# Token fusion, attention and a routed feed-forward layer on one core: odd heads' keys copied by VectorE, row transposes later, two more blocks multiplied in split form, and the first stage reordered

## The chip, the cores and the metric

One core of a Trainium2 chip runs the whole program in one launch. The metric is device time in microseconds (us) of that core, median over runs. The profile is one execution of the same program, recorded by the hardware. Engines are named as TensorE (PE in the rows; its weight loads are PEld), VectorE (DVE), ScalarE (ACT), GpSimd (POOL) and SyncE (SP, which here only issues DMAs).

## What is computed

```python
# x: 16 images 3x96x96, txt: 16 x 77 x 256; 114 tokens of 256 numbers an image
patches = 36 patches of 16x16x3 an image                 # 768 numbers each
z = layernorm(layernorm(patches)*g1+b1 @ W_proj + b_proj)*g2+b2
h = concat([cls, z]) + pos_emb ; h = concat([h, txt])    # 114 rows an image
h = h + attention(layernorm(h))                          # 16 heads of 16, causal, softmax, w_proj
# feed-forward, 8 experts of 256 -> 1024 -> 256, each token goes to one
p = softmax(layernorm(h) @ gate_w); e = argmax(p)
h = h + p[e] * (gelu(x @ w1[e] + b1[e]) @ w2[e] + b2[e])
```

## The kernel before, in words

Each engine has its own program, written out by hand, and runs it in order; semaphores order the engines against each other. An engine that waits holds up all that stands behind the wait in its own program. There are four stages.

**Patches.** The 96 rows (16 images x 6 patch rows) are the partitions. For each of the 6 patch columns `w`, VectorE takes mean and variance (`patch_stats`), GpSimd makes 1/sigma, VectorE normalises (`patch_norm`), TensorE transposes six 96x128 pieces (`patch_T`, L824) into two PSUM banks, `2*(w%2)` and the next, and ScalarE evicts them with scale and bias (`patch_evict`, L635). The banks are reused by the column after next. A tile `t` is then multiplied (`patch_mm`, L834, six passes; tile `t` needs columns `2u` and `2u+1`, `u = t % 3`) into bank 4 or 5, and VectorE does the second layer norm in `tile_stats` and `tile_rows`. Between the products TensorE transposes the attention weights (`weight_T`). `keep_awake(n)` issues n dummy matmuls of 114x456 (L815). GpSimd adds `ln2_b` to the position rows (`add_ln2_b`, L521). SyncE moves the finished rows to `rows`, each image in its own column.

**Attention.** 17 steps, `attention(s)`, one image each, software-pipelined: in step `s` the engines work on entry `f = s` (scores and softmax), `n = s+1` (projections), `m = s+2` (transposes of the normalised rows, `norm_T`, L887), `b = s-1` (output projection, residual) and `r = s-2` (router logits). Heads are in four groups `g` of four; a group's scores lie in bank `2+g`. VectorE takes the largest of each row (`largest`, L1458) and subtracts it into `probs` (`subtract_largest`, L1465), ScalarE does exp over the whole group (`exponentiate`, L732), TensorE transposes (`probs_T`, L967), and ScalarE copies out groups 0, 1 and 3 (`copy_pT`, L726) while VectorE copies group 2 (L1546). Then TensorE sums and weighs the values (L1043, L1050). `k_pair` holds the keys twice, once with the odd heads zeroed and once with the even heads zeroed (`copy_k(n, 0)`, `copy_k(n, 1)`, both on ScalarE, L682). Groups 2 and 3 get their causal mask by ScalarE's `write_mask` (L670), groups 0 and 1 by a TensorE matmul (`mask`, L907).

**Routing** is spread over steps 14 to 16 and the start of the feed-forward stage. After 13 images the first `EARLY` = 4 blocks of 128 tokens are filled, and the last 18 once all images are known (`late_ranks`, `tell`, `read_tokens`, `read_weights`, `tag`).

**Feed-forward.** 22 blocks of 128 tokens. GpSimd gathers a block (L565) when the block four before it is finished and scatters results (L573). TensorE transposes it (`block_T`, L1064), `hidden` (L1079) makes 8 x 128 hidden numbers, ScalarE does gelu (L782), and the second product has two forms. `down_whole` (L1104) multiplies in float32: 8 matmuls of 128x256, each recorded as two. `down` (L1091) multiplies split operands: VectorE's `split_act` (L1594, L1596) and `lower_w2` (L1602) and ScalarE's `upper_w2` (L772) make an upper and a lower part in float32r, and 24 matmuls add three products. Before the change blocks 0 to 3 and the last are whole and all others split. VectorE's order in a turn `k` of the loop is `split_act(k)`, `lower_w2(k)` twice, `copy_block(k+2)` (L1581), `finish_block(k-1)` (L1612 adds the bias, L1615 weighs and adds the residual).

Of the kernel before, what the change touches and what calls it, by code (L numbers as in the profile page):

```python
# [15 lines left out]
ALU = mybir.AluOpType  # L16
# [24 lines left out]
def fusion_program(nc, x, txt, ln1_g, ln1_b, w_patch, b_patch, ln2_g, ln2_b, cls_token, pos_emb,  # L41
# [25 lines left out]
    RING = 4  # L67
    PIECES = 3
# [16 lines left out]
    with ExitStack() as ctx:  # L85
# [187 lines left out]
        px_Tcopied = sem("px_Tcopied")  # L273
        pz_ps = sem("pz_ps")
# [22 lines left out]
        k_copied = sem("k_copied")  # L297
        v_ps = sem("v_ps")
# [51 lines left out]
        y_biased = sem("y_biased")  # L350
# [15 lines left out]
        def attention_steps(eng, step):  # L366
# [5 lines left out]
            for s in range(B - LN1_AHEAD, B + 1):  # L372
                step(s, s % 2)

# [12 lines left out]
        def _(sp):  # L387
# [22 lines left out]
            sp.wait_ge(cls_done, 1)  # L410
            sp.dma_start(rows[0:1, :, :], cls_pos[:, 0:1, :].to_broadcast([1, B, E])).then_inc(ld_txt, 16)
# [9 lines left out]
            for t in range(TILES):  # L421
                place_tile(t)
            for a in range(2):
                sp.wait_ge(ld_rows[a], ROW_LOADS)
# [36 lines left out]
        def _(pool):  # L461
# [137 lines left out]
            pool.wait_ge(to_row_done, 1)  # L599
            store_block(0)  # L600
# [3 lines left out]
            load_block(RING)  # L604
            for k in range(1, NBLK):
# [10 lines left out]
        def _(act):  # L616
# [13 lines left out]
            def patch_evict(w):  # L630
                par = w % 2
                act.wait_ge(px_T, w + 1)
                for c in range(PC):
                    src = bank[2 * par + c // 3][:, (c % 3) * R:(c % 3 + 1) * R]
# [6 lines left out]
            for w in range(G):  # L641
# [31 lines left out]
            def copy_q(n):  # L673
# [3 lines left out]
                act.activation(q_sb, A[:, 0:EC * T].rearrange("p (c t) -> p c t", c=EC), ACT.Copy)\  # L677
# [20 lines left out]
            copy_k(0, 1)  # L698
            copy_v(0, 0)
            copy_xnT(1, 1)  # L700
# [18 lines left out]
            def attention(s, par):  # L719
# [9 lines left out]

                def exponentiate(g):  # L730
                    act.wait_ge(shifted, NG * f + g + 1)
                    act.activation(probs[:, g, :, :], probs[:, g, :, :], ACT.Exp, scale=float(DK) ** -0.5)\  # L732
                       .then_inc(exp_done, 1)
# [6 lines left out]
                if f is not None:  # L740
                    exponentiate(0)
# [10 lines left out]
                if n is not None:  # L752
# [5 lines left out]
                    copy_k(n, 1)  # L758
# [16 lines left out]
            def expert(k, par, split=True):  # L775
# [11 lines left out]
                if split:  # L787
                    act.wait_ge(y_ps, k)
                    upper_w2(k, e)

            expert(0, 0, split=False)
            copy_x2T(B - 1)
            expert(1, 1, split=False)
            exp_logits(1, FIRST, B)
            expert(2, 0, split=False)
            expert(3, 1, split=False)
# [947 lines left out]
```

## Time and profile before

| | |
|---|---|
| median of 3 runs | 371.19 us (370.25 to 372.44) |
| profiled execution, its own time | 371.99 us |
| span of its trace | 369.8 us, clock 0.981 |
| busy: PE, DVE, ACT, POOL | 342.7 (93%), 279.7 (76%), 208.5 (56%), 110.2 (30%) us |
| patches up to the first scores | 0 to 45.8 us |
| attention steps 0 to 16 | 45.8 to 207.8 us, 9.5 us a step in the middle |
| feed-forward | 207.8 to 369.8 us |

The profiled execution took 2.2 us more than its span, and 0.8 us more than the median. Times in rows are us from the start of the span; "idle before" is time in which the engine had nothing to run, and behind the arrow stands what ended it.

### The profile page before, as it was taken

To read this page: it belongs to the slowest core of one execution; us is meant where nothing else is said; L and a number is where in the kernel's file an instruction comes from. 1 tells how busy PE (TensorE), PEld (TensorE's weight loads), DVE (VectorE), ACT (ScalarE), POOL (GpSimd) and SP (SyncE) were. 2 spreads that over 40 slices of the span, in tenths; PEclk is the share of its full clock that TensorE was granted. 3 is DMA by queue.
4 is the path that set the end of the run, shared out by engine and by line. 5 is a ranking of instruction groups with operands and counts; after the bars stand their busy time and mean duration, and the time that the engine had idled before them with its cause. 6 is when DMAs were issued, how large, how long until landed. Compare 5 with 4: busy or idle time off the path is not lost.

```text
span 369.8 us, 9699 instructions
## 1 busy us (share of the span) xinstructions
PE 342.7 (93%) x3318; PEld 301.5 (82%) x3318; DVE 279.7 (76%) x570; ACT 208.5 (56%) x502; POOL 110.2 (30%) x192
## 2 busy tenths in 40 slices
PE   4989989999999999999988899999999999999991
PEld 2667777887888888888865699999999999999991
DVE  1866778999999989998897547357887878877860
ACT  1571466666666667666662353355756657656540
POOL 5452612222222222222000502404325234234221
PEclk9989999999999999999996999999999999999997
DMA  7471069920000000000005597747557466573000
GB/s 189 152 229 61 23 194 352 349 81 26 27 28 25 25 25 25 25 25 27 27 28 194 171 358 283 291 143 250 201 178 266 173 221 235 167 246 92 30 4 0
DMA packets 24350, 50.35 MB, mean 136 GB/s; under 512 B 2130, under 2 KB 14587, under 8 KB 24195
## 3 DMA queue, kind: packets, MB, share of 16 engines
q1 hardware_dynamic: 20699, 41.56, 33.7%
q0 software_dynamic: 2816, 7.64, 6.2%
q10 hardware_dynamic: 808, 0.79, 0.7%
q8 instruction: 16, 0.26, 0.3%
q14 instruction: 11, 0.09, 0.1%
HBM read 43.78 MB, written 6.62 MB: 136 GB/s over the span
## 4 chain that ended last, share of the span: by engine, by line
PE 81%; DVE 6%; DMA 5%; ACT 3%; issue 2%; DVEq 0%; SPq 0%; POOL 0%; POOLq 0%; ACTq 0%
PE bank L1079 19%; PE bank L1091 13%; PE bank L967 7%; PE bank L895 7%; PE bank L1104 5%; PE bank L834 5%; PE bank L990 4%; PE bank L1043 4%; PE bank L901 3%; PE bank L1050 3%; PE bank L1006 3%; DMA rows_room<-token_rows,from_row 2%; DMA experts<-in_x_dram 2%; ACT w_ring L726 2%; DVE smax L1458 2%
## 5 line engine op out<-in xcount | busy, mean ns | idle before, releaser
L1079 PE MATMUL bank<-blkT,w_ring 128*128 128x128 f32 x704 | 82.5, 275 | 0.0
L1079 PEld LDWEIGHTS bank<-blkT,w_ring 128*128 128x128 f32 x704 | 80.8, 192 | 0.2
L782 ACT ACTIVATE rows_room<-bank,b1T 128x128 f32<-128x128 f32 x176 | 49.9, 367 | 26.1 <-PE bank L1079 26.1
L772 ACT ACTIVATE w_up<-experts 128x1024 fp32r x34 | 34.1, 1050 | 35.6 <-PE bank L1091 32.2
L732 ACT ACTIVATE w_ring<-w_ring 114x456 f32<-114x456 f32 x64 | 36.2, 582 | 27.6 <-DVE w_ring L1465 27.5
L565 POOL DMA_INDIRECT rows_room<-token_rows,from_row x22 | 22.9, 1043 | 78.4 <-DVE blk_out L1615 71.1
L1458 DVE TENSOR_REDUCE smax<-bank 114x4 f32<-114x456 f32 x64 | 38.6, 624 | 4.2 <-PE bank L990 3.6
L1602 DVE TENSOR_TENSOR w_low<-experts,w_up 128x1024 fp32r<-128x1024 f32 x34 | 40.0, 1217 | 0.0
L507 POOL TENSOR_TENSOR rs<-mv,eps 114x1 f32<-114x1 f32 (+1 forms) x31 | 5.9, 191 | 114.2 <-DVE mv L1541 95.4
L1091 PE MATMUL bank<-w_up,act_up 128*128 128x256 f32 x136 | 39.8, 293 | 0.0
L573 POOL DMA_INDIRECT out_dram<-blk_out,to_row x22 | 28.3, 1285 | 34.5 <-DVE blk_out L1615 29.3
L1465 DVE TENSOR_TENSOR w_ring<-bank,smax 114x456 f32<-114x456 f32 x64 | 38.5, 620 | 0.0
L1091 PE MATMUL bank<-w_up,act_low 128*128 128x256 f32 x136 | 38.4, 282 | 0.0
L1091 PE MATMUL bank<-w_low,act_up 128*128 128x256 f32 x136 | 38.2, 281 | 0.0
L967 PE MATMUL bank<-ident,w_ring 114*114 114x114 f32 x256 | 32.8, 269 | 2.0 <-ACT w_ring L732 1.8
L895 PE MATMUL bank<-work,attn_w 128*128 128x114 f32 x256 | 31.4, 276 | 0.6 <-ACT work L666 0.6
L895 PEld LDWEIGHTS bank<-work,attn_w 128*128 128x128 f32 x256 | 29.8, 192 | 1.4 <-issue 1.4
L967 PEld LDWEIGHTS bank<-ident,w_ring 114*114 114x114 f32 x256 | 26.8, 140 | 4.3 <-ACT w_ring L732 3.9
L1475 DVE RECIPROCAL work<-bank 128x228 f32<-128x228 f32 x16 | 25.3, 1582 | 6.0 <-PE bank L1043 6.0
L726 ACT ACTIVATE w_ring<-bank 114x456 f32<-114x456 f32 x49 | 26.7, 548 | 4.9 <-PE bank L967 3.8
L1594 DVE CAST act_up<-rows_room 128x1024 fp32r<-128x1024 f32 x17 | 11.8, 695 | 20.8 <-PE bank L1091 17.4
L1091 PEld LDWEIGHTS bank<-w_up,act_up 128*128 128x128 f32 x136 | 25.6, 188 | 0.3
(179 smaller groups left out, 632.0 us busy)
## 6 DMA issues: line engine op xcount, KB each, us to landing
w_ring<-in_L_ffn_w_dram SPq DMA_DIRECT2D x22, 1024.0 KB, 5.0
experts<-in_L_ffn_w_dram SPq DMA_DIRECT2D x8, 1024.0 KB, 11.8
token_rows<-work SPq DMA_DIRECT2D x16, 228.0 KB
experts<-in_x_dram SPq DMA_DIRECT2D x3, 576.0 KB, 7.1
rows_room<-in_txt_dram SPq DMA_DIRECT2D x1, 1232.0 KB
attn_w<-in_L_ffn_b_dram SPq DMA_DIRECT2D x1, 1024.0 KB, 9.2
experts<-in_L_tok_W_proj_dram ACTq DMA_DIRECT2D x2, 384.0 KB, 5.4
experts<-in_L_attn_w_attn_dram SPq DMA_DIRECT2D x1, 768.0 KB, 4.4
```

Of the source, the lines that this page charges most:

```text
L573: pool.indirect_dma_start(out=out_rows, out_offset=bass.IndirectOffsetOnAxis(ap=to_row[:, k:k + 1].bitcast(U32), axis=0), in_=blk_out[:, k ...
L726: act.activation(probsT[:, g, :, :, :], bank[2 + g][0:T, 0:HG * T].rearrange("p (c v t) -> p c v t", c=EC, v=2), ACT.Copy).then_inc(copied, 1)
L732: act.activation(probs[:, g, :, :], probs[:, g, :, :], ACT.Exp, scale=float(DK) ** -0.5)\
L772: act.activation(w2_up[:, part, :], w2_sb[:, bass.ds(e, 1), part, :], ACT.Copy)\
L782: ins = act.activation(actT[:, par, c, :], bank[2 * par + c // 4][:, c % 4 * 128:(c % 4 + 1) * 128], ACT.Gelu, bias=b1T[:, bass.ds(e * FC ...
L895: ins = pe.matmul(A[:, m * T:(m + 1) * T], w_attnT[:, k, m * 128:(m + 1) * 128], xnT[:, par, k, :], start=(k == 0), stop=(k == EC - 1))
L967: ins = pe.matmul(bank[2 + g][0:T, i * T:(i + 1) * T], probs[:, g, i, :], ident[0:T, 0:T], start=(i == 0), stop=(i == HG - 1), is_transpos ...
L1079: ins = pe.matmul(bank[2 * par + n][:, j * 128:(j + 1) * 128], w1_now[:, slot, c, f * 128:(f + 1) * 128], blkT[:, par, c, :], start=(c == ...
L1091: ins = pe.matmul(bank[4 + par][:, 0:E], a[:, c, :], w[:, c, :], start=(c == 0 and n == 0), stop=(c == FC - 1 and n == 2))
L1458: dve.tensor_reduce(smax[:, g, :], bank[2 + g][0:T, 0:HG * T].rearrange("p (h t) -> p h t", h=HG), AX.X, ALU.max).then_inc(max_done, 1)
L1465: dve.tensor_tensor(probs[:, g, :, :], bank[2 + g][0:T, 0:HG * T].rearrange("p (h t) -> p h t", h=HG), smax[:, g, :].unsqueeze(2).to_broad ...
L1602: dve.tensor_tensor(w2_low[:, part, :], w2_sb[:, bass.ds(e, 1), part, :], w2_up[:, part, :].bitcast(F32), ALU.subtract).then_inc(w2_split, 1)
```

## The change

- Patches: the last column (`w = 5`) is transposed into banks 6 and 7 without a wait for an eviction, and VectorE evicts it (`last_evict`) instead of ScalarE, behind `tile_stats(0)`. `patch_mm(0)` is in two halves with `patch_T(3)` between them. The dummy matmuls ahead of `patch_T(0)` and of `patch_mm(0)` are 21 and 2 instead of 24 and 4. GpSimd's `add_ln2_b` waits for the last `patch_norm`. VectorE's `tile_rows` of tiles 1, 2 and 4 stand later, the class row is stored behind the first tile.
- Before step 0: the masks of groups 0 to 2 stand between `norm_T(0)` and `project_qk(0)`; `project_v(0)` stands behind the scores of step 0.
- Attention: for group 0 VectorE only takes the negated largest value, and ScalarE does four exps (one a head, 114x114) straight from the scores with it as bias. The factor 1/4 moves from all exps into `copy_q`. The keys of odd heads are copied by VectorE (`copy_odd_k`), ahead of its copy of the third group of probabilities; ScalarE's `copy_k` waits for it. `norm_T(m)` moves from ahead of `probs_T(1..3)` to behind them.
- Feed-forward: blocks 2 and 3 are multiplied in split form (`WHOLE = 2`). `late_ranks` stands ahead of `block_T(2)`, the telling of tokens behind `down_whole(0)`, and half of `hidden(0)` ahead of `normed_T`. VectorE's order is changed to match, `copy_block(4)` stands ahead of the second weights. `finish_block` first does bias x weight + residual, which does not need the product, then product x weight + that. `down` waits for `blk_done` in place of `y_biased`. GpSimd gathers block 4 before it stores block 0.

```diff
+            return 6 if w == G - 1 else 2 * (w % 2)            # patch_bank(w)
...
-            add_ln2_b(0)
-            tile_rstd(0)
-            add_ln2_b(1)
-            add_ln2_b(2)
-            for t in range(1, TILES - 2):
+            pool.wait_ge(px_norm, G)
+            for u in range(WP):
+                add_ln2_b(u)
+            for t in range(TILES - 2):
...
             def copy_k(n, v):
+                act.wait_ge(k2_copied, n + 1)
...
             copy_k(0, 0)
-            copy_k(0, 1)
+            copy_xnT(1, 1)
             copy_v(0, 0)
-            copy_xnT(1, 1)
...
+                def exponentiate_scores():
+                    act.wait_ge(max_done, NG * f + 1)
+                    if not early(f, 1):
+                        act.wait_ge(pT_ps, NG * (f - 1) + 1)
+                    for h in range(HG):
+                        ins = act.activation(probs[:, 0, h, :], bank[2][0:T, h * T:(h + 1) * T], ACT.Exp,
+                                             bias=smax[:, 0, h:h + 1])
+                    ins.then_inc(exp_done, 1)
...
                     copy_k(n, 0)
-                    copy_k(n, 1)
...
-            keep_awake(24)
+            keep_awake(21)
...
-            keep_awake(4)
+            keep_awake(2)
             pe.wait_ge(ld_patch, PATCH_LOADS)
-            patch_mm(0)
+            patch_mm(0, range(0, PC // 2))
             patch_T(3)
+            patch_mm(0, range(PC // 2, PC))
             patch_T(4)
+            pe.wait_ge(pg_ready, 1)
             patch_T(5)
...
-            pe.wait_ge(px_Tcopied, G)
+            for g in range(NG - 1):
+                if g == 2:
+                    pe.wait_ge(pz_biased, TILES - 1)
+                mask(g)
             project_qk(0, 0)
-            project_v(0, 0)
+            pe.wait_ge(pz_biased, TILES)
+            mask(NG - 1)
             norm_T(1, 1)
-            pe.wait_ge(pz_biased, TILES)
-            for g in range(NG):
-                mask(g)
...
+                if early(s, 1):
+                    pe.wait_ge(xnT_copied, 2)
+                    project_v(0, 0)
...
-                if m is not None:
-                    norm_T(m, par)
                 if f is not None:
                     probs_T(1)
                     probs_T(2)
                     probs_T(3)
+                if m is not None:
+                    norm_T(m, par)
...
             hidden(3, 3)
-            e = whole_expert(2)
-            down_whole(2, 0, e, 0)
+            down(2, 0, [0])
             block_T(4, 0)
-            down_whole(2, 0, e, 1)
+            down(2, 0, [1])
             hidden(4, 0)
...
             block_T(5, 1)
-            e = whole_expert(3)
-            down_whole(3, 1, e, 0)
-            down_whole(3, 1, e, 1)
+            down(3, 1)
...
+            def copy_odd_k(n):
+                dve.wait_ge(q_copied, n + 1)
+                dve.tensor_scalar(k_pair[:, :, 1, :], A[:, EC * T:2 * EC * T].rearrange("p (c t) -> p c t", c=EC),
+                                  in_pair[:, 1:2], None, ALU.mult).then_inc(k2_copied, 1)
...
-                    subtract_largest(0)
...
+                if n is not None and f is not None:
+                    copy_odd_k(n)
                 if f is not None and not routing:
                     dve.wait_ge(pT_ps, NG * f + 3)
...
-                dve.wait_ge(y_ps, k + 1)
                 if not early(k, 2):
                     dve.wait_ge(st_out[par], 8 * (k - par))
-                dve.tensor_tensor(y, bank[4 + par][:, 0:E], b2_bc[:, e, :], ALU.add).then_inc(y_biased, 1)
-                dve.wait_ge(y_biased, k + 1)
...
+                dve.wait_ge(y_begun, k + 1)
+                dve.wait_ge(y_ps, k + 1)
+                dve.scalar_tensor_tensor(out=y, in0=bank[4 + par][:, 0:E], scalar=slot_weight[:, bass.ds(k, 1)],
+                                         in1=y, op0=ALU.mult, op1=ALU.add).then_inc(blk_done, 1)
...
             finish_block(2, 2, expert_of((0, 2), first))
+            split_act(3, 1)
+            for half in range(2):
+                lower_w2(3, half, expert_of((0, 3), first))
             dve.wait_ge(weights_ps, 2)
```

## Rows read from the trace of the kernel before

**Rows 1.** The page: its head, and one load (KB each, us to landing).

```profile
span 369.8 us, 9699 instructions
...
experts<-in_L_attn_w_proj_dram SPq DMA_DIRECT2D x1, 256.0 KB, 4.8
```

**Rows 2.** Windows: span, busy us of each engine, granted clock, DMA.

```profile
26.00:28.00 2.00, 2.00 (x6) 1.37 (x5) 0.00 (x0) 1.21 (x4) 0.00 (x0) 0.50 0.77 246
```

**Rows 3.** TensorE's timeline, patches up to step 0 (start, us, ...).

```profile
17.95 2.80 PE L834 MATMUL bank<-experts 128*96 128x256 f32 x12
...
23.48 0.69 PE L824 MATMUL bank<-ident,w_ring 96*128 96x96 f32 x6 [1.73 <-ACT experts L635]
24.00 7.03 PE L834 MATMUL bank<-experts 128*96 128x256 f32 x24
...
42.06 2.01 PE L895 MATMUL bank<-work,attn_w 128*128 128x114 f32 x16 [0.62 <-ACT work L666]
...
45.84 1.04 PE L990 MATMUL bank<-work 32*114 32x228 f32 x16
```

**Rows 4.** VectorE's timeline, patches up to step 0.

```profile
19.46 0.61 DVE L1184 TENSOR_SCALAR w_ring<-experts,pmv,prs 96x768 f32<-96x768 f32 x1
20.78 1.17 DVE L1184 TENSOR_SCALAR w_ring<-experts,pmv,prs 96x768 f32<-96x768 f32 x1 [0.71 <-POOL prs L509]
...
36.92 0.43 DVE L1235 BATCH_NORM_STATS2 six<-rows_room 114x6 f32<-114x256 f32 x1 [0.21 <-DMA rows_room<-experts]
...
44.96 0.76 DVE L1206 SCALAR_TENSOR_TENSOR experts<-experts,zrs 96x256 f32<-96x256 f32 x1 [0.78 <-POOL zrs L509]
```

**Rows 5.** GpSimd's timeline, patches.

```profile
20.81 0.73 POOL L521 TENSOR_TENSOR experts<-experts 96x256 f32<-96x256 f32 x1
```

**Rows 6.** ScalarE's timeline, patches (the first three evictions).

```profile
13.82 5.92 ACT L635 ACTIVATE experts<-bank,pg 128x96 f32<-128x96 f32 x18 [10.46 <-PE bank L824]
```

**Rows 7.** TensorE's timeline in a middle step.

```profile
116.64 0.58 PE L967 MATMUL bank<-ident,w_ring 114*114 114x114 f32 x4
...
118.12 1.35 PE L967 MATMUL bank<-ident,w_ring 114*114 114x114 f32 x12
...
120.25 0.98 PE L1043 MATMUL bank<-w_ring,ones_pair 114*32 114x228 f32 x16 [0.40 <-ACT w_ring L726]
```

**Rows 8.** ScalarE's timeline in the same step.

```profile
113.86 0.36 ACT L706 ACTIVATE work<-bank 128x228 f32<-128x228 f32 x1 [1.03 <-PE bank L940]
...
117.70 1.11 ACT L732 ACTIVATE w_ring<-w_ring 114x456 f32<-114x456 f32 x2
...
119.51 0.55 ACT L726 ACTIVATE w_ring<-bank 114x456 f32<-114x456 f32 x1 [0.25 <-PE bank L967]
```

**Rows 9.** TensorE's timeline in step 14, which has no norm_T.

```profile
184.74 1.52 PE L967 MATMUL bank<-ident,w_ring 114*114 114x114 f32 x12
```

**Rows 10.** VectorE's timeline in the middle step.

```profile
114.58 0.39 DVE L1484 TENSOR_TENSOR work<-bank,work 128x228 f32<-128x228 f32 x1
...
117.03 1.16 DVE L1465 TENSOR_TENSOR w_ring<-bank,smax 114x456 f32<-114x456 f32 x2
```

**Rows 11.** The chain that ended last, feed-forward and tail (start, us, what).

```profile
240.88 3.72 PE bank L1104 x16
...
248.39 2.87 PE bank L1091 x24
...
362.37 0.44 DVE blk_out L1612
...
362.83 0.50 DVE blk_out L1615
```

**Rows 12.** VectorE's timeline at the start of the feed-forward stage.

```profile
219.61 0.16 DVE L1650 TENSOR_TENSOR count<-count,bank 114x8 f32<-114x8 f32 x1 [1.47 <-PE bank L927]
...
224.47 0.75 DVE L1403 TENSOR_TENSOR tag_room<-in_blk,tags 114x576 bf16<-114x576 bf16 x1
...
246.58 2.35 DVE L1602 TENSOR_TENSOR w_low<-experts,w_up 128x1024 fp32r<-128x1024 f32 x2
```

More of the change, by code:

```diff
@@ L67, in fusion_program @@
     RING = 4
+    WHOLE = 2
     PIECES = 3
@@ L639, in patch_evict @@
                 ins.then_inc(px_Tcopied, 1)
-            for w in range(G):
+            for w in range(G - 1):
                 patch_evict(w)
@@ L1124, in _ @@
             hidden(1, 1, [0])
-            find_logits(B - 1)
+            late_ranks()
+            block_T(2, 2)
             hidden(1, 1, [1])
-            block_T(2, 2)
             pe.wait_ge(blk_ex_done, 1)
@@ L1132, in _ @@
             down_whole(0, 0, e, 0)
-            late_ranks()
             down_whole(0, 0, e, 1)
+            pe.wait_ge(tokens_tagged, 2)
+            tell(OX[:, TELLS:TELLS + 2 * LATE], tagged2, B, 0, 2).then_inc(tokens_ps, 1)
             hidden(2, 2)
@@ L1186, in patch_norm, with last_evict @@
                                   ALU.subtract, ALU.mult).then_inc(px_norm, 1)
+            def last_evict():
+                w = G - 1
+                first = patch_bank(w)
+                dve.wait_ge(px_T, w + 1)
+                for c in range(PC):
+                    src = bank[first + c // 3][:, (c % 3) * R:(c % 3 + 1) * R]
+                    ins = dve.tensor_scalar(pxT[:, c, w // 2, :, w % 2, :].rearrange("p a (h b) -> p a h b", h=G),
+                                            src.rearrange("p (a b h) -> p a h b", a=2, h=G),
+                                            pg[:, c // 2, 0, c % 2:c % 2 + 1], pg[:, c // 2, 1, c % 2:c % 2 + 1],
+                                            ALU.mult, ALU.add)
+                ins.then_inc(last_Tcopied, 1)
             def tile_stats(t):
@@ L1224, in _ @@
             tile_stats(0)
+            last_evict()
+            dve.wait_ge(ld_z, Z_LOADS)
             tile_rows(0)
+            tile_stats(1)
             dve.wait_ge(ld_cls, 32)
@@ L1228, in _ @@
                .then_inc(cls_done, 1)
-            for t in range(1, TILES - 2):
-                tile_stats(t)
-                tile_rows(t)
+            tile_stats(2)
+            tile_rows(1)
+            tile_rows(2)
+            tile_stats(3)
+            tile_rows(3)
             def gather_ln1(n, entries, places):
@@ L1573, in attention @@
                     aggregate_ln1(range(par, par + 1))
+            copy_odd_k(0)
             attention_steps(dve, attention)
@@ L1678, in _ @@
             dve.wait_ge(ld_b2, 16)
+            dve.wait_ge(tokens_ps, 2)
+            read_tokens(OX[:, TELLS:], EARLY, LATE)
             finish_block(0, 0, expert_of((0, 0), first))
             copy_block(3, 1)
-            dve.wait_ge(tokens_ps, 2)
-            read_tokens(OX[:, TELLS:], EARLY, LATE)
+            split_act(2, 0)
+            for e in range(X):
+                dve.wait_ge(ld_w2[e], 16)
+            for half in range(2):
+                lower_w2(2, half, expert_of((0, 2), first))
             finish_block(1, 1, expert_of((0, 1), first))
+            copy_block(4, 0)
             dve.wait_ge(l_exp, 2)
@@ L1698, in _ @@
             finish_block(2, 2, expert_of((0, 2), first))
+            split_act(3, 1)
+            for half in range(2):
+                lower_w2(3, half, expert_of((0, 3), first))
             dve.wait_ge(weights_ps, 2)
@@ L1701, in _ @@
             copy_block(5, 1)
-            for e in range(X):
-                dve.wait_ge(ld_w2[e], 16)
             with dve.Fori(1, (NBLK - 2) // RING) as i:
```

115 lines of the change are left out of this document (64 added, 51 removed).

## The prediction

> **What bounds the kernel.** I read the page first, then the granted clock and busy time by stretches, then the chain that ended last, and then the timelines of each engine around every place that the diff touches. TensorE is busy for 93% of the span of 369.8 us [rows 1], so only three things can shorten the kernel: its holes, its stretches at half clock, and its own work.
>
> The reader is to see three kinds of stretch. In the patches TensorE stands 1.73 us before the last transposes, because their banks are still being evicted, and right behind that hole its clock is 0.50, that is 1.2 GHz: the 24 records of two products take 7.03 us, where 12 take 2.80 at full clock [rows 2, 3]. In a middle attention step (9.5 us) TensorE works without a hole except 0.40 us at its end, before the sums, where it waits for ScalarE's copy of the last group [rows 7]. In the feed-forward stage TensorE has no hole worth naming up to the last product.
>
> **Patches: price.** `patch_T(3)` no longer stands behind the whole product. The product starts at 17.95 [rows 3] (its second column is evicted at about 17.8: 12 of 18 evictions of 0.33 us from 13.82 [rows 6]). Half of it is 1.35, so `patch_T(3)` ends near 19.9 and its eviction of 1.97 runs 20.0 to 22.0 (before: 21.3 to 23.3). The second half and two sets of transposes of 0.5 each end at 22.2; bank 6 needs no eviction. The next product needs columns 2 and 3, ready at 22.1. So TensorE has no hole there and I expect it to keep its clock: products at 22.25 to 24.95 and 24.95 to 27.6. VectorE's six evictions lie in between. The trace has no such operation; bounds are 0.16 each (the slope between its 228 and 456 element instructions, carried to 96) and ScalarE's 0.33, so 1.0 to 2.0 us from about 23.0. I take 1.2, nearest the VectorE rows, which ends at 24.2; at 2.0 it is 25.0, still 0.1 of harm. The two products ended at 31.03 before, so this part gives 3.4 us. The weights to be transposed next are there: the last was issued at 19.4 and took 4.8 [rows 1], and 24.2 is before 27.6.
>
> One term in it hangs on GpSimd. The last normalisation took 1.17 us where the one before took 0.61, and GpSimd's addition of 0.73 ran at the same time [rows 4, 5]. The change puts that addition behind it. If it then takes 0.61 it ends at 21.4, before its transposes; if the 1.17 had another cause it ends at 21.95 and the first of the two products starts 0.3 us later.
> The Trainium skill (GPSIMD Engine Reference, Specifications) says that GpSimd shares its SBUF interfaces with VectorE and contends with two-port or two-input instructions; by it the sum is as above, without it the gain of the part would be 3.1, and it would also have the additions slow `tile_stats(0)` a little, which nothing waits for.
>
> **Up to the first scores.** From the second product to the last one all is TensorE's own work, with 0.25 of holes, so the last product ends at 37.8 in place of 41.2. The three masks fill the 0.62 hole before the projection [rows 3], which starts 3.4 earlier, near 38.65, and ends at 40.6. Then `copy_odd_k(0)` is the new wait. It stands in VectorE's program behind the last `tile_rows`. VectorE's path to there: from the first layer norm at 36.92 to the end of that instruction at 45.7 it is 8.8 us with 1.2 of waiting for rstd at either end [rows 4]. Moved to 33.5 (rows of tile 2 finished at 30.3, and 3.2 us for their transfer, as in the trace from 33.7 to 36.9), and with less waiting since its last product comes 3.4 earlier, it ends at about 41.4. Then `copy_odd_k` (0.39 by L1484, same 128x228 out of PSUM [rows 10]; bounds 0.30 and 0.62), ScalarE's `copy_k` behind it 0.43, scores at about 42.35. Before it was 45.84 [rows 3]. TensorE stands for about 1.4 us here, and ScalarE and VectorE copy one after the other where one overlapped the other's wait. This gives 3.5 in all; 4.2 if VectorE is on time, 2.7 if the copies are at their upper bounds and the rows come late.
>
> **Steps 0, 1 and 15.** Step 0 gets `project_v` (0.86) in front of its projection; ScalarE's `copy_q` therefore comes later and eats what the missing subtraction gives: +0.1. In steps 1 and 15 the chain runs through VectorE's eight instructions of group maxima and subtractions; one falls away, 0.54 by two in 1.16 [rows 10]: -0.5 each.
>
> **The middle steps** (2 to 14). Here are most of the edits, and I cost them at nearly nothing. What ends a step is: probabilities of group 0 transposed (ends 117.22), ScalarE's copy, two exps that end at 118.81, four transposes, ScalarE's last copy from 119.51, sums at 120.25 [rows 7, 8]. `norm_T` (0.20) stands ahead of the twelve transposes before and would fill the hole afterwards. But step 14, with no `norm_T`, is the experiment already made: its twelve transposes start after the projection at once and take 1.52 us in place of 1.35 [rows 7, 9]. They wait for the last exp. So moving `norm_T` takes away 0.20 and the wait for ScalarE gives 0.17 to 0.18 back. VectorE's subtraction of group 0 goes (-0.54) and `copy_odd_k` comes (+0.30 to 0.39): VectorE's copy of group 2 is done earlier than before, and not on the path. ScalarE's four exps cost, by its 96-element evictions, 0.33 each [rows 6], 1.3 in place of 0.5; it stands idle at that place from 114.22 [rows 8] until the projection, so this is hidden; one key copy of 0.34 to 0.43 goes behind the masks, which lets the next scores start up to 0.07 earlier. I take 0.05 a step for 13 steps: -0.6. Both ends: 0 and 0.25 a step.
>
> **Feed-forward.** Two products in split form: 2.87 for 3.72 [rows 11], twice: -1.7 on TensorE, which is the bound. What feeds them is dearer. (a) The tokens of the last 18 blocks: VectorE takes from 219.61 to 225.2 [rows 12] and now has one block copy (+0.4) in it: 6.0. TensorE now has between `late_ranks` and `tell` 0.22 + 1.8 + 3.6 = 5.6 of work. Hole: 0.5. (b) Count from the end of `tell`, T. TensorE's own order puts `hidden(2)` to T+3.6, `down_whole(1)` to 7.35, `hidden(3)` to 10.95, both halves of `down(2)` with `block_T(4)` to 14.05, `hidden(4)` to 17.65, tell and `block_T(5)` to 18.25, then `down(3)`. ScalarE's gelu of block 2 ends at T+5.4, VectorE has its split ready at 9.6, in time. Then VectorE waits for `block_T(4)` at 12.8 to copy it, and only behind that come the weights of the last images and their tags (2.5, to 15.7), the row numbers (0.6), `finish_block(2)` (1.0), `split_act(3)` (1.85, to 19.2) and the lower halves of the weights, 1.2 each [rows 12], to 20.4 and 21.6. TensorE starts `down(3)` at 20.45 and not at 18.25. Hole: 2.2. Sum of the stage's start: 0.5 + 2.2 - 1.7 = +1.0. Bounds: no hole -1.7, VectorE a further 1 us late +2.0.
>
> In the loop `finish_block` has two instructions as before, 0.48 in place of 0.42 for the first: the gather starts 0.06 later and the one turn in which TensorE waits for it loses that. At the end only one instruction follows the last product: from 362.37 to 362.83 goes, -0.5 [rows 11].
>
> **Sum** against the profiled execution of 371.99: -3.5 + 0.1 - 1.0 - 0.6 + 1.0 - 0.5 = -4.5, 367.5. That execution stands 0.8 above the median of the runs shown, so 371.19 - 4.5 = 366.7 us.
>
> **The rivals.**
> 1. *The step does get shorter* (VectorE's earlier subtractions let ScalarE's exps move up): 0.2 to 0.25 a step over 13 steps, a further -2.3: 364.4. For it: the hole of 0.40 is there. Against it: step 14. 0.17.
> 2. *The start gives back*: first scores only 0.8 to 1.5 earlier, since rows or VectorE's queue come later than I place them; 369.3. For it: my path crosses four engines and two transfers. Against it: the hole and the half clock are certain to be touched. 0.13.
> 3. *The clock falls in a new hole.* Behind 1.73 us of standing it fell [rows 2, 3], and I put in one of 1.4 and one of 2.2. TensorE at half speed for 3.4 us loses 1.7, for twice that 3.4: 368.4 to 370.1. Against it: around both holes TensorE is busy with long products, and holes of 0.9 left the clock alone. 0.12.
> 4. *Slower: ScalarE becomes the bound of every step.* The four exps must fit, with `copy_q` (0.34) and the exp of group 1 (0.58), between 114.25 and the end of the transposes of group 0 at 117.22: 2.05 us, 0.51 each. Above that every step grows by four times the excess. At 0.65 each it is 0.56 a step over 15 steps, +8.4: 375.1. The nearest rows give 0.33 between starts and 0.47 for one, under the limit. 0.05.
> 5. *It does not do what it says*: start and feed-forward cancel, within 0.5%: 370.5. 0.03.
>
> My own case has 0.50, with 364.8 to 368.8 as its range.
>
> **Numbers.** Below 369.33 is faster by over 0.5%, about what a measurement of this kernel can tell from no change. Faster: 0.50 + 0.17 + half of rival 2 and over half of rival 3 (0.13) = 0.80; rival 4 slower 0.05, and 0.01 for what I do not see; the rest, 0.14, the same. Range 362.8 to 370.4: it takes in rival 1 with an equal gain at the start, and rivals 2 and 3.
>
> **What would show it.** Right: the 1.73 hole before the last transposes is gone and 22 to 28 us is at clock 1.00; first scores at 42 to 43; step length 9.45 to 9.5, with the hole before the sums down to about 0.2 but `probs_T` three times at 1.5; VectorE's instructions before the sums earlier by 0.2; a hole of 2 us before the product of block 3, ended by `lower_w2`; one instruction after the last product. Wrong: a step of 9.3 (rival 1) or of 9.6 and more (rival 4), scores after 44 (rival 2), a clock of 0.50 in 42 to 50 or behind block 3 (rival 3).

## The result and the profile after

Changed kernel: 369.46 us (median of 20 runs, 367.59 to 372.15) against 371.68 us (20 runs); ratio 0.9938, 95% interval 0.9918 to 0.9958. That is 0.6% faster, half of the 1.2% forecast. The profiled execution took 369.39 us, 2.6 under the one of before; its span is 367.6. Medians in this document are over all executions of a kernel and ratios over its fast ones, which matters for one run only: `ffn_order`'s median is 367.17 without its one slow execution. The page of the changed kernel begins:

```profile
span 367.6 us, 9764 instructions
...
PE 341.4 (93%) x3329; PEld 300.3 (82%) x3329; DVE 286.8 (78%) x584; ACT 212.2 (58%) x532; POOL 109.5 (30%) x192
```

TensorE's busy share is what it was, 93%. So the shares don't say what happened; the path has to be cut at marks that both traces have. I cut it at four kinds of marks: on TensorE's timeline at the first scores, at the sums (first instruction of each group of `ones_pair` products) and at the end of TensorE's last product, and on GpSimd's at the first gather:

| stretch | before | after | moved | forecast |
|---|---|---|---|---|
| up to the first scores | 45.84 | 44.16 | -1.68 | -3.5 |
| first scores to sums of step 1 | 17.02 | 17.98 | +0.96 | -0.4 |
| 13 middle steps | 124.09 | 121.89 | -2.20 | -0.6 |
| sums of step 14 to the first gather | 16.59 | 15.01 | -1.58 | -0.5 |
| first gather to the last product | 158.68 | 161.18 | +2.50 | +1.0 |
| rest of the span, and outside it | 9.77 | 9.18 | -0.59 | -0.5 |
| sum | 371.99 | 369.39 | -2.60 | -4.5 |

**The start.** TensorE's timeline from the last transposes to step 0:

```profile
21.20 1.21 PE L844 MATMUL bank<-ident,w_ring 96*128 96x96 f32 x12
22.25 2.79 PE L856 MATMUL bank<-experts 128*96 128x256 f32 x12
25.24 2.80 PE L856 MATMUL bank<-experts 128*96 128x256 f32 x12 [0.21 <-issue]
...
41.06 0.36 PE L911 MATMUL bank<-ident,work 114*128 114x114 f32 x2
44.16 1.88 PE L1016 MATMUL bank<-work 32*114 32x228 f32 x16 [2.75 <-ACT work L695]
45.97 1.91 PE L925 MATMUL bank<-attn_w,work 128*114 128x256 f32 x4
```

The hole of 1.73 and the products at half speed are gone [rows 3]: two products now take 5.6 us. Everything after it is 3.0 us earlier, the first projection ends at 41.0, and then TensorE stands for 2.75 us. What it stands for is on VectorE's and ScalarE's timelines:

```profile
22.62 0.81 DVE L1239 SCALAR_TENSOR_TENSOR experts<-experts,zmv 96x256 f32<-96x256 f32 x1
...
30.68 0.48 DVE L1248 SCALAR_TENSOR_TENSOR experts<-experts,zrs 96x256 f32<-96x256 f32 x1 [0.57 <-POOL zrs L521]
...
34.85 0.43 DVE L1282 BATCH_NORM_STATS2 six<-rows_room 114x6 f32<-114x256 f32 x1 [1.12 <-DMA rows_room<-experts]
...
42.29 0.76 DVE L1248 SCALAR_TENSOR_TENSOR experts<-experts,zrs 96x256 f32<-96x256 f32 x1 [0.77 <-POOL zrs L521]
42.98 0.44 DVE L1499 TENSOR_SCALAR work<-bank,in_pair 128x228 f32<-128x228 f32 x1
```

```profile
43.45 0.45 ACT L695 ACTIVATE work<-bank,in_pair 128x228 f32<-128x228 f32 x1 [2.03 <-DVE work L1499]
```

VectorE's copy of the odd heads' keys (L1499) needs only the projection, but stands behind the last `tile_rows` (L1248); ScalarE's copy (L695) waits for it. Behind that hole the granted clock is at half, from 44.2 to 47.6 (windows: length, busy us of PE, PEld, DVE, ACT, POOL, clock, DMA share, GB/s):

```profile
44.00:46.00 2.00, 1.84 (x17) 1.29 (x17) 0.01 (x1) 0.15 (x1) 0.00 (x0) 0.55 0.21 57
46.00:48.00 2.00, 2.00 (x10) 1.64 (x8) 2.00 (x4) 0.08 (x1) 0.00 (x0) 0.60 0.19 23
48.00:50.00 2.00, 2.00 (x20) 2.00 (x20) 1.86 (x4) 1.60 (x7) 0.00 (x0) 1.00 0.99 350
```

The same 16 score products took 1.04 before [rows 3] and take 1.88 here. By the sums of step 0 the whole gain of the patches is gone (53.33 before, 53.25 after).

**A middle step**, on TensorE, ScalarE and VectorE (to be read against [rows 7], [rows 8] and [rows 10]):

```profile
114.98 0.58 PE L992 MATMUL bank<-ident,w_ring 114*114 114x114 f32 x4
115.40 1.03 PE L925 MATMUL bank<-attn_w,work 128*114 128x256 f32 x4
116.27 1.49 PE L992 MATMUL bank<-ident,w_ring 114*114 114x114 f32 x12
117.59 0.36 PE L911 MATMUL bank<-ident,work 114*128 114x114 f32 x2
117.79 0.55 PE L931 MATMUL bank<-mask_bf,ident_bf 114*114 114x456 bf16 x2
118.42 0.98 PE L1073 MATMUL bank<-w_ring,ones_pair 114*32 114x228 f32 x16
```

```profile
112.50 1.09 ACT L747 ACTIVATE w_ring<-bank,smax 114x114 f32<-114x114 f32 x4
...
116.05 1.05 ACT L753 ACTIVATE w_ring<-w_ring 114x456 f32<-114x456 f32 x2
...
117.79 0.55 ACT L738 ACTIVATE w_ring<-bank 114x456 f32<-114x456 f32 x1 [0.25 <-PE bank L992]
```

```profile
117.11 0.42 DVE L1499 TENSOR_SCALAR work<-bank,in_pair 128x228 f32<-128x228 f32 x1
117.45 0.62 DVE L1599 COPY w_ring<-bank 114x456 f32<-114x456 f32 x1
```

The twelve transposes take 1.49 instead of 1.35, `norm_T` (L911) behind them fills the time in which ScalarE copies, and the sums start 0.08 behind the end of that copy (L738). The four exps take 1.09 together, in time that ScalarE had free.

**Step 15 and 16.** Ten dummy products stand between the last transposes of probabilities and the sums; before, they took 4.02 us (TensorE's timeline):

```profile
193.74 3.40 PE L835 MATMUL bank<-mask_bf,ident_bf 114*114 114x456 bf16 x10 [0.77 <-ACT w_ring L738]
```

**Feed-forward.** TensorE before block 3's second product, VectorE's work in that time, the chain's entry for the product, and the clock:

```profile
235.94 0.42 PE L1094 MATMUL bank<-ident,rows_room 128*128 128x128 f32 x2
238.24 0.36 PE L1122 MATMUL bank<-w_up,act_up 128*128 128x256 f32 x1 [1.89 <-DVE w_low L1657]
```

```profile
230.73 0.42 DVE L1635 COPY blkT<-bank 128x256 f32<-128x256 f32 x1 [1.95 <-PE bank L1094]
...
232.50 1.06 DVE L1450 TENSOR_TENSOR tag_room<-in_blk,tags 114x864 bf16<-114x864 bf16 x1
...
235.72 1.23 DVE L1651 TENSOR_TENSOR act_low<-rows_room,act_up 128x1024 fp32r<-128x1024 f32 x1
236.86 2.37 DVE L1657 TENSOR_TENSOR w_low<-experts,w_up 128x1024 fp32r<-128x1024 f32 x2
```

```profile
238.24 4.61 PE bank L1122 x24
242.85 3.57 PE bank L1109 x32
246.64 2.87 PE bank L1122 x24
```

```profile
240.00:242.00 2.00, 2.00 (x11) 2.00 (x10) 0.00 (x0) 0.00 (x0) 0.00 (x0) 0.50 0.58 229
```

The hole is where it was forecast, 1.89 against 2.2. What was not in the sum stands behind it: the product takes 4.61 where the next one takes 2.87, with the clock at half from 238.8 to 242.2. VectorE stood idle for 1.95 us ahead of its block copy (L1635), with the weights' tags, which need no block, queued behind it.

### The profile page after: what moved, and what is told of

Same layout as the page of the kernel before. It is cut to its first block, busy times and chain, and to the rows that moved or that the text cites. A ratio compares the mean times of both kernels' runs of the same rounds, so it can differ in the third digit from the quotient of the medians.

```text
span 367.6 us, 9764 instructions
## 1 busy us (share of the span) xinstructions
PE 341.4 (93%) x3329; PEld 300.3 (82%) x3329; DVE 286.8 (78%) x584; ACT 212.2 (58%) x532; POOL 109.5 (30%) x192
## 4 chain that ended last, share of the span: by engine, by line
PE 75%; DVE 9%; DMA 5%; ACT 4%; issue 3%; SPq 1%; POOL 1%; DVEq 1%; POOLq 0%; ACTq 0%
PE bank L1109 18%; PE bank L1122 14%; PE bank L919 7%; PE bank L992 7%; PE bank L1016 5%; PE bank L1073 4%; PE bank L925 4%; PE bank L1080 3%; PE bank L1035 3%; DMA rows_room<-token_rows,from_row 2%; DMA experts<-in_x_dram 2%; PE bank L856 2%; PE bank L1136 2%; ACT w_ring L738 2%; PE bank L1094 1%
## 5 line engine op out<-in xcount | busy, mean ns | idle before, releaser
L791 ACT ACTIVATE w_up<-experts 128x1024 fp32r x38 | 38.1, 1052 | 39.8 <-PE bank L1122 39.8
L1122 PE MATMUL bank<-w_up,act_up 128*128 128x256 f32 x152 | 45.3, 298 | 1.9 <-DVE w_low L1657 1.9
L1657 DVE TENSOR_TENSOR w_low<-experts,w_up 128x1024 fp32r<-128x1024 f32 x38 | 44.7, 1218 | 0.0
L1122 PE MATMUL bank<-w_up,act_low 128*128 128x256 f32 x152 | 43.6, 287 | 0.0
L1122 PE MATMUL bank<-w_low,act_up 128*128 128x256 f32 x152 | 43.4, 286 | 0.0
L992 PE MATMUL bank<-ident,w_ring 114*114 114x114 f32 x256 | 33.5, 269 | 1.2 <-ACT w_ring L753 1.0
L738 ACT ACTIVATE w_ring<-bank 114x456 f32<-114x456 f32 x49 | 26.6, 548 | 11.9 <-PE bank L992 11.8
L584 POOL DMA_INDIRECT out_dram<-blk_out,to_row x22 | 27.2, 1235 | 18.3 <-DVE blk_out L1672 12.8
L1122 PEld LDWEIGHTS bank<-w_up,act_up 128*128 128x128 f32 x152 | 29.3, 193 | 2.1 <-issue 2.1
L1649 DVE CAST act_up<-rows_room 128x1024 fp32r<-128x1024 f32 x19 | 13.3, 700 | 22.1 <-PE bank L1122 20.9
L1122 PEld LDWEIGHTS bank<-w_low,act_up 128*128 128x128 f32 x152 | 29.6, 195 | 0.0
L1122 PEld LDWEIGHTS bank<-w_up,act_low 128*128 128x128 f32 x152 | 29.3, 192 | 0.0
```

Source lines behind the costliest of these rows:

```text
L584: pool.indirect_dma_start(out=out_rows, out_offset=bass.IndirectOffsetOnAxis(ap=to_row[:, k:k + 1].bitcast(U32), axis=0), in_=blk_out[:, k ...
L738: act.activation(probsT[:, g, :, :, :], bank[2 + g][0:T, 0:HG * T].rearrange("p (c v t) -> p c v t", c=EC, v=2), ACT.Copy).then_inc(copied, 1)
L791: act.activation(w2_up[:, part, :], w2_sb[:, bass.ds(e, 1), part, :], ACT.Copy)\
L992: ins = pe.matmul(bank[2 + g][0:T, i * T:(i + 1) * T], probs[:, g, i, :], ident[0:T, 0:T], start=(i == 0), stop=(i == HG - 1), is_transpos ...
L1122: ins = pe.matmul(bank[4 + par][:, 0:E], a[:, c, :], w[:, c, :], start=(c == 0 and n == 0), stop=(c == FC - 1 and n == 2))
L1657: dve.tensor_tensor(w2_low[:, part, :], w2_sb[:, bass.ds(e, 1), part, :], w2_up[:, part, :].bitcast(F32), ALU.subtract).then_inc(w2_split, 1)
```

## The experiments

All start from the changed kernel; every time is a median, every ratio is against the kernel before on the same chip, with its 95% interval. The other columns are from one profiled execution of each kernel, by the marks of the table above. No run takes back the edits of the patch stage alone; what they gave is read from the trace.

| kernel | time, us | ratio | first scores | to sums 1 | middle step | 14 to gather | gather to last product |
|---|---|---|---|---|---|---|---|
| a0 | 368.81 | 0.9907 [0.9872, 0.9942] | 43.75 | 19.21 | 9.378 | 14.62 | 160.42 |
| start_fill | 367.81 | 0.9874 [0.9824, 0.9924] | 43.90 | 16.35 | 9.377 | 15.01 | 161.70 |
| start_order | 364.68 | 0.9810 [0.9757, 0.9864] | 41.97 | 16.36 | 9.380 | 14.63 | 160.57 |
| ffn_order | 367.64 | 0.9852 [0.9797, 0.9907] | 43.94 | 19.44 | 9.380 | 14.62 | 158.05 |
| ffn_whole | 368.26 | 0.9907 [0.9877, 0.9937] | 43.79 | 17.84 | 9.372 | 15.09 | 159.18 |
| step_normT | 368.90 | 0.9915 [0.9886, 0.9945] | 44.00 | 19.40 | 9.410 | 14.63 | 161.67 |
| step_oddk | 373.76 | 1.0046 [1.0021, 1.0070] | 44.35 | 18.25 | 9.637 | 14.89 | 162.49 |
| step_group0 | 375.03 | 1.0103 [1.0077, 1.0129] | 43.80 | 18.53 | 9.755 | 16.17 | 159.84 |
| step_old | 375.18 | 1.0090 [1.0056, 1.0124] | 43.50 | 18.82 | 9.663 | 16.42 | 160.15 |
| both | 362.87 | 0.9773 [0.9728, 0.9819] | 42.07 | 16.34 | 9.382 | 15.31 | 158.38 |
| both_fill | 362.35 | 0.9764 [0.9717, 0.9812] | 42.31 | 16.36 | 9.378 | 14.63 | 158.87 |
| both_whole | 363.83 | 0.9799 [0.9762, 0.9836] | 41.65 | 16.36 | 9.379 | 14.62 | 159.57 |

**a0: the changed kernel again**, no edit.

> The changed kernel itself, as the ground for the others on the same chip. Measured ratio to the kernel before so far 0.994. Theory 1 (two new holes of TensorE, of 2.7 us before the first scores and of 1.9 us before the product of block 3, each followed by about 3.4 us at half clock, give back what the patches gained): both holes and both stretches at clock 0.5 come again. Rival (the clock's falls are chance of the one profiled execution): at most one of the two falls shows again, and the time is the same.

368.81, and in its trace the hole before the first scores is 2.8 us again, with half clock from 42.9 to 49.8, twice as long as in the first profile. But behind block 3's hole of 1.87 the clock stayed at 1.00 (windows, columns as above):

```profile
240.00:241.00 1.00, 1.00 (x11) 1.00 (x10) 0.48 (x2) 0.00 (x0) 0.00 (x0) 1.00 0.99 401
```

This is the rival's case: one of the two falls came again. One and the same kernel loses clock at block 3 in one execution and not in the other. The executions without a profile vary too: of the 29 of the changed kernel in both measurements, the 9 with a mean granted clock of 0.982 to 0.984 took 368.8 to 372.2 us, the 7 with 0.991 or 0.992 took 367.1 to 368.7.

**start_fill: dummy products in the hole.**

```diff
             norm_T(1, 1)
+            keep_awake(12)
             pe.wait_ge(v_ones, 1)
```

> Twelve dummy matmuls stand in the hole before the first scores; nothing else is changed and the scores can start no earlier. Theory 1: the clock stays at 1.00 from 44 to 48 us, scores, values and projection of step 0 are 1.7 to 1.9 us faster together, and the time is 1.5 to 1.9 us under the changed kernel's. Rival A (step 0 is bound by VectorE and ScalarE whatever TensorE's clock is): the sums of step 0 stay at 53.2 us and the time changes by under 0.4 us.

The scores start no earlier (43.90), but the clock stays (window, columns as above):

```profile
45.00:46.00 1.00, 1.00 (x6) 0.86 (x7) 1.00 (x2) 0.00 (x0) 0.00 (x0) 1.00 0.20 56
```

From the scores to the sums of step 1 it is 16.35 in place of 17.98 (the changed kernel's first profile, 3.4 us at half clock) and 19.21 (a0, 6.8 us at half clock). The half clock behind this hole alone is worth 1.6 to 2.9 us. The whole time is only 1.0 under a0, less than the 1.5 expected and with intervals that overlap, so the times alone don't show it; in its profiled run the clock fell at block 3, where a0's did not.

**start_order: the first entry's keys both copied by ScalarE**, which is free then.

```diff
             def copy_k(n, v):
-                act.wait_ge(k2_copied, n + 1)
+                if not early(n, 1):
+                    act.wait_ge(k2_copied, n + 1)
...
             copy_k(0, 0)
+            act.activation(k_pair[:, :, 1, :], A[:, EC * T:2 * EC * T].rearrange("p (c t) -> p c t", c=EC),
+                           ACT.Identity, scale=in_pair[:, 1:2]).then_inc(k2_copied, 1)
...
-            copy_odd_k(0)
             attention_steps(dve, attention)
```

> For the first entry alone ScalarE copies both halves of the keys, so that nothing waits for VectorE's queue; all later entries as in the changed kernel. Theory 1: scores start at 42.2 in place of 44.2 us, the hole shrinks from 2.7 to 0.8 us and the clock stays, together 3.3 to 3.9 us less. Rival A: the start of the scores moves by 2 us but the sums of step 0 by less than 1. If the clock falls in spite of the short hole, the gain is 2.0.

TensorE's timeline, and a window behind the hole:

```profile
41.97 1.04 PE L1019 MATMUL bank<-work 32*114 32x228 f32 x16 [0.84 <-ACT work L712]
42.95 1.12 PE L928 MATMUL bank<-attn_w,work 128*114 128x256 f32 x4
```

```profile
42.00:44.00 2.00, 2.00 (x22) 1.56 (x22) 1.68 (x3) 0.08 (x1) 1.18 (x2) 1.00 0.09 26
```

The hole is 0.84, the clock stays at 1.00, scores start 1.8 earlier and the next stretch is 2.9 shorter than in a0. By the marks that is 4.6 us, by the times 4.1. So the start's gain is real, and one instruction in the wrong queue took it.

**ffn_order: the weights' tags ahead of the block copy on VectorE.**

```diff
             finish_block(1, 1, expert_of((0, 1), first))
-            copy_block(4, 0)
             dve.wait_ge(l_exp, 2)
...
             tag(tagged2, in_blk2, 2, 2 + PIECES).then_inc(weights_tagged, 1)
+            copy_block(4, 0)
```

> VectorE makes the last images' weights and their tags before it copies block 4, while it would otherwise wait 1.95 us for that block; nothing else is changed. Theory 1: the split of block 3 is ready before TensorE asks for it, the hole of 1.9 us before its product is gone (under 0.4 left) and so is the stretch at half clock behind it (1.7): 3.0 to 3.6 us less. Rival B (the hole moves on to a later wait, of the copy of block 4 or of the tags): the time changes by under 1 us and TensorE waits elsewhere between 225 and 243 us.

TensorE's timeline at the same place:

```profile
237.23 0.42 PE L1094 MATMUL bank<-ident,rows_room 128*128 128x128 f32 x2
237.49 0.36 PE L1122 MATMUL bank<-w_up,act_up 128*128 128x256 f32 x1
237.68 0.28 PE L1122 MATMUL bank<-w_low,act_up 128*128 128x256 f32 x1
```

No idle time is left, and from gather to last product it is 158.05, which is 2.4 under a0 and 0.6 under the kernel before. Under the changed kernel's first profile, which lost clock there, it is 3.1. The 3.0 to 3.6 expected of the time did not come: it is 1.2 under a0, and the intervals overlap, so the times alone don't settle it. The start still had its 2.8 us hole and lost clock here.

**ffn_whole: blocks 2 and 3 multiplied whole**, as before the change; VectorE's and ScalarE's splitting for these two blocks goes too.

```diff
-    WHOLE = 2
+    WHOLE = 4
...
-            down(2, 0, [0])
+            e = whole_expert(2)
+            down_whole(2, 0, e, 0)
             block_T(4, 0)
-            down(2, 0, [1])
+            down_whole(2, 0, e, 1)
...
-            down(3, 1)
+            e = whole_expert(3)
+            down_whole(3, 1, e, 0)
+            down_whole(3, 1, e, 1)
```

> The changed kernel with blocks 2 and 3 multiplied whole, as before the change; all other orders stay. Theory 1: the split form saves 1.7 us of TensorE's time and costs a hole of 1.9 and 1.7 at half clock, so without it the time is 1.5 to 2.2 us less. Rival C (the split form pays, and the hole comes from the changed order of tokens, tags and copies): the time is 1.0 to 1.7 us more.

The same time as a0 within the intervals (0.9907 both), with a stage that is 1.2 us shorter by the marks; neither expectation (1.5 to 2.2 less, 1.0 to 1.7 more) shows in the time. As the change places it, the split form of blocks 2 and 3 earns nothing that can be seen.

**step_normT: the transposes of rows back ahead of those of the probabilities.**

```diff
+                if m is not None:
+                    norm_T(m, par)
                 if f is not None:
                     probs_T(1)
                     probs_T(2)
                     probs_T(3)
-                if m is not None:
-                    norm_T(m, par)
```

> The changed kernel with norm_T(m) back ahead of the twelve transposes. The changed kernel's middle step is 9.37 us, the old one 9.54. Theory S1 (as forecast: the move alone gives nothing, since the transposes then wait for ScalarE's last exp): the step stays within 0.03 of 9.37 and the time within 0.4 us. Rival S2 (the move fills the hole before the sums and is most of the 0.17): the step goes back to 9.50 or more, 1.7 to 2.4 us over 13 steps.

The step grows by 0.03 and the time doesn't change. The move is worth almost nothing, as step 14 of the trace of before said.

**step_oddk: ScalarE copies the odd heads' keys from entry 1 on.**

```diff
             def copy_k(n, v):
-                act.wait_ge(k2_copied, n + 1)
+                if early(n, 1):
+                    act.wait_ge(k2_copied, n + 1)
...
                     copy_k(n, 0)
+                    act.activation(k_pair[:, :, 1, :], A[:, EC * T:2 * EC * T].rearrange("p (c t) -> p c t", c=EC),
+                                   ACT.Identity, scale=in_pair[:, 1:2]).then_inc(k2_copied, 1)
...
-                if n is not None and f is not None:
-                    copy_odd_k(n)
```

> The changed kernel with the odd heads' keys of all entries but the first copied by ScalarE, behind its copy of the even ones. Theory S3 (earlier keys let the scores start without a gap, 0.07 to 0.13 a step): the step grows to 9.44 to 9.50, 0.9 to 1.7 us in all. Rival (the keys are not on the path): unchanged within 0.3 us.

9.637 a step, 0.26 more, twice the most that was expected. TensorE's timeline shows what the scores now wait for (L779 is the key copy added to ScalarE):

```profile
121.18 0.97 PE L1083 MATMUL bank<-w_ring,work 114*32 114x114 f32 x32
122.39 1.04 PE L1019 MATMUL bank<-work 32*114 32x228 f32 x16 [0.24 <-ACT work L779]
```

**step_group0: group 0 as before**, VectorE subtracts and ScalarE makes one exp.

```diff
-                    exponentiate_scores()
+                    exponentiate(0)
...
-                                      AX.X, ALU.max, negate=(g == 0)).then_inc(max_done, 1)
+                                      AX.X, ALU.max).then_inc(max_done, 1)
...
                         largest(1)
+                    subtract_largest(0)
```

> The changed kernel with the softmax of group 0 as before: VectorE subtracts, ScalarE does one exp over 456 columns; the factor stays in the queries. Theory S4 (in the middle steps it gives nothing, in steps 0, 1 and 15, which run through VectorE, 0.5 each): time 1.0 to 1.6 us longer, the middle step within 0.03 of 9.37. Rival (VectorE with both the subtraction and the key copy becomes late for its copy of group 2): the step grows by 0.1 or more, 2.5 us and more in all.

9.755 a step; 0.38 more, as the rival had it. Here it is the sums that wait, for VectorE's copy of group 2 (L1600), which stands behind a subtraction and a key copy and ends at 120.50, 0.20 behind ScalarE's last copy:

```profile
120.89 0.98 PE L1073 MATMUL bank<-w_ring,ones_pair 114*32 114x228 f32 x16 [0.59 <-DVE w_ring L1600]
```

**step_old: the two diffs above together**, the division of work of the kernel before.

> The changed kernel with the attention step's division of work as before in both respects: VectorE subtracts the maxima of group 0 and ScalarE makes one exp of it, and ScalarE copies both key halves from entry 1 on. Each of the two undone alone made the step longer than in the kernel before (9.64 and 9.76 against 9.55). If the two need each other, both undone give 9.50 to 9.55 a step, 0.15 over the changed kernel's 9.38, and some 2.5 us over its 368.8, 371.3. If their losses add, the step is 10.0 and the time 378.

9.663 a step: neither 9.55 nor 10.0. The two losses (0.26 and 0.38) don't add to one; each edit needs the other, since the subtraction that leaves VectorE makes the room that the key copy takes. The step is 0.12 longer than before the change, and the time, 375.18, is 3.9 over the 371.3 expected. Averaged over the middle steps and counted from the scores, transposes and exps end as in the kernel before, but the scores start at 1.89 behind the sums and not at 1.77, although the last key copy ends at 1.64 and 1.65. That is the whole difference of the step. One semaphore more stands between them; whether it is the reason was not tried.

**both: start_order and ffn_order together.**

> The changed kernel with both reorderings: the first entry's two key halves copied by ScalarE, and the weights' tags ahead of the copy of the eleventh-hour token block on VectorE. If the two lost places (the hole before the first scores and the one before block 3's second product) are independent, the gains add: 4.1 and 1.2 under the changed kernel's 368.8, so 363.5 us (362.8 to 364.3), first scores at 42.0, no wait of TensorE for the lowered weights of block 3, granted clock 1.00 from 40 to 50 and from 234 to 246. If what ffn_order gained was only the clock kept in that run, or is taken by another wait in the feed-forward start, it comes out as the first reordering alone did, 364.7.

362.87, 2.3% under the kernel before and its interval wholly under the changed kernel's. The first two stretches and the last are as in the two runs alone. Its interval overlaps `start_order`'s, so that the second edit adds to the first rests on the marks (158.38 against 160.57 in the last stretch), not on the times.

**both_fill: six dummy products in what is left of the hole.**

```diff
             norm_T(1, 1)
+            keep_awake(6)
             pe.wait_ge(v_ones, 1)
```

> As the run before with six idle products of TensorE just ahead of the first scores, where 0.8 us of hole is left with the first entry's keys on ScalarE. If the clock is already kept there (1.00 in 40 to 50), filling gives nothing: the same time within 0.4 us, as the scores wait for the same key copy. If the remaining hole still costs clock in some runs, it gains 0.5 to 1 us.

362.35 with overlapping intervals; the stretch behind the hole is the same (16.36 and 16.34). Where the clock is kept there is nothing to fill for.

**both_whole: start_order and ffn_whole together.**

> The keys of the first entry on ScalarE, and blocks 2 and 3 multiplied whole as in the kernel before, with no other order on VectorE. If the split form of blocks 2 and 3 is worth its 1.7 us once its feed is on time, this is slower than the kernel with both reorderings, by about 1 us (364.5). If the split form brings nothing even then, the two are within 0.5 us.

363.83 against 362.87; the intervals overlap. By the marks the last stretch is 1.2 longer than in `both`. The split form of two blocks is then worth about 1 us once it is fed in time; by the times this stays likely and not shown.

## Why the forecast was half right

1. *Patches, -3.4.* Right, by the trace: products 22.25 to 28.04 at full clock (forecast 22.25 to 27.6), the last product ends 3.0 earlier. The eviction by VectorE took 1.79, in the bounds of 1.0 to 2.0, and was covered. The last normalisation, now clear of GpSimd's additions, took 0.68 in place of 1.17, and the last instruction of `tile_stats(0)`, which reads two tiles in SBUF and now runs beside them, 0.81 in place of 0.50. The Trainium skill (GPSIMD Engine Reference, Specifications) says that GpSimd shares its SBUF interfaces with VectorE and contends with its instructions of two SBUF inputs; the 0.81 agrees with that.
2. *First scores at 42.35.* This is the first of two steps that failed: the wait for `copy_odd_k(0)`. They came at 44.16. The prediction named `copy_odd_k(0)` as the new wait, and put VectorE there at 41.4; it came at 42.98. The first rows landed at 34.85 and not at 33.5: `tile_rows(2)`, which now comes behind `tile_rows(1)` and a wait of 0.57, ended at 31.16 in place of 30.3, and the transfer took 3.7 in place of 3.2. The path from there to the copy took 8.1 in place of 7.9. So "TensorE stands for about 1.4 us here" became 2.75. `start_order` shows that none of it was needed: 41.97.
3. *The clock.* This is the second step that failed, and the dearer one: the sum puts half clock behind the two new holes at nothing. The ground given was that TensorE is busy around them and that holes of 0.9 left the clock alone, but the one hole of their size in the trace (1.73) had half clock behind it. It cost 1.6 and 1.5 of the 4.7 us by which the three late stretches missed. Rival 3 had a chance of 0.12 and was what happened, at both places that it named. "Holes of 0.9 left the clock alone" held at the start (0.84 in `start_order`), but not around step 15: there holes of 0.5 to 0.8 follow each other, and the clock fell in 7 of the 14 profiled executions, that of before among them (half from 195.3 to 202.1). Eight profiled executions had a hole of 2.74 to 2.78 before the first scores, and all eight had half clock that began within it or up to 1.5 us behind it. At block 3 eight executions had a hole of 1.9, and three of them had half clock behind it. The price at the start was 1.6 to 3.1 (17.98 with 3.4 us at half clock and `ffn_order`'s 19.44 with 6.8 us, less 16.35), at block 3 1.5 (from hidden product 4 to hidden product 5 it is 10.73 here and 9.23 in a0), against the 1.7 to 3.4 of the rival.
4. *Steps 0 and 1, -0.4.* Right in kind once the clock is kept: 16.35 against 17.02, -0.7. In `start_order` step 0 takes 7.46 for 7.50 (forecast +0.1) and step 1 8.89 for 9.53 (forecast -0.5).
5. *Middle steps, 0.05 each.* The mechanism was right in the main (`norm_T` about nothing, four exps hidden, VectorE in time), the size was not: 0.17. The means over the middle steps, counted from the sums, give three parts: scores start at 1.71 in place of 1.77 (forecast up to 0.07); the exps of groups 2 and 3 run in 1.05 in place of 1.09 and all behind them is 0.04 earlier; and the sums come 0.08 behind ScalarE's last copy in place of 0.14. The reason of that last part is open: VectorE's copy of group 2 is not it, for in the kernel before it ended 0.15 us or more ahead of ScalarE's last copy in steps 2 to 13.
6. *Step 15, -0.5.* Measured -1.6 up to the gather. Counted from the sums of step 14 the dummy products start 0.96 earlier, of which 0.4 is clock too: from the start of the third group's transposes to the end of the fourth's it was 1.82, mostly at half clock, and is 1.41. That leaves about the 0.5 forecast. The dummy products take 3.40 for 4.02, as less of them ran at half clock; in a0 they took 2.10. Without the rearrangement of group 0 this stretch stays at 16.2 to 16.4, with 6.8 us at half clock in both runs, so the edit and the clock can't be told apart there.
7. *Feed-forward, +1.0.* Holes of 0.56 and 1.89 for forecast 0.5 and 2.2. Less the clock's 1.5 the measured +2.5 is +1.0. In a0, where the clock was kept there, it is +1.7: the waits of `block_T` for gathers add up to 1.6 us in it, and to 0.8 both in the kernel before and in the changed kernel's first profile. I had put their growth at 0.06.
8. *Tail, -0.5.* The last block's scatter starts 0.87 behind the last product and not 1.37: right. The span kept only 0.2 of it, since from the scatter's start to the end of the span it is 6.5 us and was 6.2; why, no run shows.

Against the forecast the table has +1.8, +1.4 and +1.5 in the first scores, the next stretch and the feed-forward stage, and -1.6, -1.1 and -0.1 in the middle steps, step 15 and the tail: +1.9 in all. The misses have two signs, and the time fell in the range partly because they cancelled.

## What to carry to other kernels

When work is moved to another engine, look for the first and the last turn of the loop: the copy that fitted VectorE in every middle step stood behind a whole other stage in the first, and cost 4 us there with what it did to the clock. A new hole that is as long as one with half clock behind it in the trace gets a term for the half clock in the sum, and is not left to a rival: at the start it came in eight of eight profiled executions, at block 3 in three of eight. And two edits that trade work between two engines are to be measured together: each of these alone, taken out, left a step longer than the kernel before.

## What the hardware showed that I had not expected

Half clock came in stretches of 3.4 or 6.8 us, apart from the last one of each trace, but not behind each hole of a given length: block 3's hole of 1.9 us was followed by it in three of eight executions, and one of 1.90 us before the first block's transposes in `step_oddk` but not in `both_fill`. One and the same kernel had it at 194.4 to 197.8 us in one execution and not in the other. So two stretches of one kernel can differ by 1 to 1.5 us between two profiles with no edit between them. Filling the hole before the first scores or making it 0.84 us or less kept the clock there in all five profiled executions that did so, and removing block 3's hole in all three.
